# Gathers six ahead instead of three, four PSUM banks for the last shared down products, and moved stores, in a two-layer transformer with routed experts

## What was changed

In the routed stage of layer 1 the gathered rows have eight buffers in place of four, each with a semaphore of its own, and the gather of expert g+6, not g+3, stands before the scatter-add of expert g-1. In the shared stage of layer 1 the four last down products go to banks 6, 0, 1 and 2 and no longer wait for a copy; VectorE, behind its table of slots, adds them from PSUM to the residual, in place of ScalarE's copy and GpSimd's add. The store of the last 512 of these rows to `sums[0]` is issued by ScalarE at the start of the routed stage. At the end of both attentions the store of the last 512 rows is issued by SyncE at the start of the next stage.

```diff
@@ -208,7 +208,7 @@
...
                 sp.dma_start(raw[:, :, :], io["wo_t"].rearrange("(b p) n -> p b n", p=P)).then_inc(s_wo, 16)
-                for c in range(NC):
+                for c in range(NC - 1):
                     sp.wait_ge(s_ln, TC * (c + 1))
...
@@ -602,6 +602,8 @@
...
             def _(sp):
+                sp.dma_start(k.rows.rearrange("(c j p) d -> c p j d", p=P, j=TC)[NC - 1],
+                             k.x[:, (NC - 1) * TC:NC * TC, :]).then_inc(k.s_rows, 16)
                 sp.dma_start(wa_raw[:, :, :], io["wa"].rearrange("(b p) n -> p b n", p=P)).then_inc(s_wa, 16)
...
@@ -1951,6 +1953,8 @@
...
         s_share, s_shared = sem("shares_made"), sem("shares_stored")
+        s_last = sem("last_residual")
+        last_bank = [bank[6], bank[0], bank[1], bank[2]]
         NU = 2 * NC
...
@@ -1967,6 +1971,8 @@
...
             def _(sp):
+                sp.dma_start(k.rows1.rearrange("(c j p) d -> c p j d", p=P, j=TC)[NC - 1, :, :, 0:D],
+                             k.x[:, (NC - 1) * TC:NC * TC, :]).then_inc(k.s_rows, 16)
                 sp.dma_start(gw_raw[:, :, :], io["gate_w"].rearrange("(b p) n -> p b n", p=P)).then_inc(s_gw, 16)
...
@@ -2021,6 +2027,8 @@
...
                 def down(c):
+                    if c == NC - 1:
+                        return
                     if c == 0:
...
@@ -2079,11 +2087,12 @@
...
                     for i in range(4 * c, 4 * c + 4):
-                        if i:
+                        if i and i <= NT - TC:
                             pe.wait_ge(s_ys, i)
+                        out = last_bank[i - NT + TC] if c == NC - 1 else bank[6]
                         t = slice(i % 4 * P, (i % 4 + 1) * P)
                         for f in range(2):
-                            mm = mm3(pe, bank[6][:, :], h_hi[:, f, t], h_lo[:, f, t], w2_hi[:, f, :], w2_lo[:, f, :],
+                            mm = mm3(pe, out[:, :], h_hi[:, f, t], h_lo[:, f, t], w2_hi[:, f, :], w2_lo[:, f, :],
                                      f == 0, f == 1)
...
@@ -2302,6 +2313,12 @@
...
                 table()
+                vec.wait_ge(k.s_rows, 2 * 16 * NC)
+                for j in range(TC):
+                    i = NT - TC + j
+                    vec.wait_ge(s_dn, i + 1)
+                    vec.tensor_tensor(k.x[:, i, :], last_bank[j][:, :], k.x[:, i, :], ALU.add).then_inc(s_last, 1)
+                vec.wait_ge(s_last, TC)
 
...
@@ -2316,7 +2333,7 @@
...
         mine = lambda p: slice(2 * (p % 2), 2 + p % 2)
-        xg = four("xg", [CAP, D + E1])
+        xg = [k.sb(f"e1_xg{p}", [CAP, D + E1], F32, ctx) for p in range(U)]
         xt_hi, xt_lo = two("xt_hi", [P, KD * CAP], F32R), two("xt_lo", [P, KD * CAP], F32R)
...
@@ -2328,9 +2345,9 @@
...
         s_v = [a for a in [k.sem(f"e1_down_loaded{q}") for q in range(U // 2)] for _ in range(2)]
-        s_g = [k.sem(f"e1_rows_gathered{p}") for p in range(NX)] * (U // NX)
+        s_g = [k.sem(f"e1_rows_gathered{p}") for p in range(U)]
         s_zero, s_wt = sem("hidden_zeroed"), sem("weights_kept")
-        gathered = lambda h, p: 16 * (U // NX * h + p // NX + 1)
+        gathered = lambda h, p: 16 * (h + 1)
         s_y = [sem(f"results_added{a}") for a in range(2)]
...
@@ -2366,9 +2383,9 @@
...
                     e = U * h + p
-                    if past(h, p, NX):
+                    if past(h, p, U):
                         pool.wait_ge(s_g[p], gathered(h, p) - 16)
-                        pool.wait_ge(s_wt, e - NX + 1)
+                        pool.wait_ge(s_wt, e - U + 1)
                     pool.indirect_dma_start(xg[p][:, :], None, k.rows1, bass.IndirectOffsetOnAxis(k.token_of[:, e:e + 1], 0)
...
@@ -2382,9 +2399,9 @@
...
                 pool.wait_ge(k.s_sums1, 16 * (NC + 2))
-                for g in range(-3, E1 + 1):
-                    if g + 3 < E1:
-                        gather((g + 3) // U, (g + 3) % U)
+                for g in range(-6, E1 + 1):
+                    if g + 6 < E1:
+                        gather((g + 6) // U, (g + 6) % U)
                     if g >= 1:
...
@@ -2438,6 +2455,8 @@
...
             def _(act):
+                act.dma_start(k.sums[0][T - CH:T, :].rearrange("(j p) d -> p j d", p=P), k.x[:, NT - TC:NT, :]).then_inc(k.s_sums0, 16)
+
                 def turned_hi(h, p):
...
```

## What the kernel has to compute

```python
# layer 1, after attention: x [2048, 512], E = 64 experts, K = 6 of them for each token, F = 192
def _routed_moe(x, topk_w, topk_ids, w_gate, w_up, w_down):
    ...                                   # buf: the rows of each expert, CAP slots
    h = silu(einsum('ech,ehf->ecf', buf, w_gate)) * einsum('ech,ehf->ecf', buf, w_up)
    out = einsum('ecf,efh->ech', h, w_down)
    ...
    return segment_sum(gathered * w, tok, num_segments=Tn)
topk_w, topk_ids = _grouped_topk(x @ gate_w, bias)
y = _routed_moe(x, topk_w, topk_ids, w_gate, w_up, w_down)
shared = silu(x @ ws_gate) * (x @ ws_up) @ ws_down
x = layernorm(x + y + shared)
```

## Baseline

| | |
|---|---|
| time, median of 3 runs | 1724.35 us (1722.8 to 1729.11) |
| profiled execution, its own time | 1738.41 us |
| span of the profile | 1736.7 us |
| granted TensorE clock, mean | 0.895 |
| TensorE busy | 1436.6 us (83%) |
| VectorE busy | 1058.2 us (61%) |
| ScalarE busy | 702.6 us (40%) |
| GpSimd busy | 615.7 us (35%) |
| DMA moved | 239.25 MB, mean 138 GB/s |

### Its profile

The page is one execution under the profiler, slowest core; times in us unless marked ns, Lnnn a source line. Parts: engine busy times, 40 slices in busy tenths (PEclk is TensorE's granted clock), DMA queues, the critical chain, the costliest instruction groups (busy, mean ns, idle before and its releaser), DMA issues. The chain is left out here.

```text
span 1736.7 us, 23451 instructions
## 1 busy us (share of the span) xinstructions
PE 1436.6 (83%) x8185; PEld 1218.3 (70%) x8186; DVE 1058.2 (61%) x1833; ACT 702.6 (40%) x1127; POOL 615.7 (35%) x611
## 2 busy tenths in 40 slices
PE   6999679996999999728997899958795888888870
PEld 5787567764999999627996888846574666666650
DVE  4788655324676676457864566745722666666666
ACT  3121041001556666414454444414122666666650
POOL 1455500001322222044644233311642555655544
PEclk8999889998999999959998899978785889988895
DMA  4000130002888888442100000023116999998947
GB/s 152 1 1 25 57 92 1 1 0 84 254 285 285 269 286 286 143 136 61 49 13 7 26 1 26 25 77 127 37 49 233 325 290 294 295 295 274 282 77 290
DMA packets 112519, 239.25 MB, mean 138 GB/s; under 512 B 13481, under 2 KB 48297, under 8 KB 112443
## 3 DMA queue, kind: packets, MB, share of 16 engines
q1 hardware_dynamic: 85227, 170.60, 28.2%
q0 software_dynamic: 18784, 51.39, 11.6%
q10 hardware_dynamic: 8432, 16.25, 2.4%
HBM read 187.49 MB, written 50.72 MB: 137 GB/s over the span
## 5 line engine op out<-in xcount | busy, mean ns | idle before, releaser
L66 PE MATMUL bank<-e_xt_hi,e_w_hi 128*128 128x256 f32 x496 | 143.0, 288 | 0.0
L2380 POOL DMA_INDIRECT sums<-e_y,r_target_of x64 | 92.2, 1440 | 138.0 <-ACT e_y L2477 110.2
L68 PE MATMUL bank<-e_xt_hi,e_w_lo 128*128 128x256 f32 x496 | 140.3, 283 | 0.0
L67 PE MATMUL bank<-e_xt_lo,e_w_hi 128*128 128x256 f32 x496 | 140.2, 283 | 0.0
L1047 POOL COPY e_index<-r_token_of 128x2 int32 (+1 forms) x31 | 8.1, 260 | 369.9 <-POOLq L602 203.3
L1148 DVE TENSOR_TENSOR e_w_lo<-e_raw,e_w_hi 128x2048 fp32r<-128x2048 f32 x31 | 71.1, 2292 | 85.2 <-ACT e_w_hi L1105 85.2
L2487 DVE TENSOR_TENSOR e_w_lo<-e_w_raw,e_w_hi 128x1536 fp32r<-128x1536 f32 x56 | 98.4, 1758 | 37.8 <-ACT e_w_hi L2451 29.7
L2372 POOL DMA_INDIRECT e_xg<-rows,r_token_of x64 | 110.3, 1724 | 27.7 <-issue 18.9
L66 PE MATMUL bank<-e_w_hi,e_xt_hi 128*96 128x384 f32 x256 | 98.7, 385 | 1.7 <-DVE e_w_lo L2487 1.7
L67 PE MATMUL bank<-e_w_lo,e_xt_hi 128*96 128x384 f32 x256 | 94.4, 369 | 0.0
L68 PE MATMUL bank<-e_w_hi,e_xt_lo 128*96 128x384 f32 x256 | 94.3, 368 | 0.0
(11 more groups left out here) (454 smaller groups left out, 4804.4 us busy)
## 6 DMA issues: line engine op xcount, KB each, us to landing
e_w_raw<-in_w_gate_up SPq DMA_DIRECT2D x56, 768.0 KB, 7.5
e_raw<-in_rw SPq DMA_DIRECT2D x62, 512.0 KB
e_w_raw<-in_w_down SPq DMA_DIRECT2D x32, 768.0 KB, 5.5
e_raw<-in_rg SPq DMA_DIRECT2D x31, 512.0 KB
results<-e_y ACTq DMA_DIRECT2D x31, 512.0 KB, 5.2
rows<-resid SPq DMA_DIRECT2D x8, 1024.0 KB, 4.3
r_w_first<-in_w_gate_up SPq DMA_DIRECT2D x8, 768.0 KB
resid<-in_x SPq DMA_DIRECT2D x4, 1024.0 KB, 13.1
```

The source lines that it names most:

```text
L66: pe.matmul(out, a_hi, b_hi, start=start, stop=False)
L67: pe.matmul(out, a_hi, b_lo, start=False, stop=False)
L68: return pe.matmul(out, a_lo, b_hi, start=False, stop=stop)
L2380: pool.indirect_dma_start(k.sums[p % 2], bass.IndirectOffsetOnAxis(k.target_of[:, e:e + 1], 0), y[p][:, :], None, compute_op=ALU.add).then ...
```

## Timing with the edit

The kernel now needs 3.0% less time.

The changed kernel took 1673.76 us (median of 4 runs, 1672.29 to 1677.97) against 1723.57 us before (1718.19 to 1729.11): a ratio of 0.9703, 95% interval 0.9671 to 0.9735, or about 50 us less. (A ratio given with an interval is not exactly the quotient of the two medians.) It is faster, and by more than the 31 us that were forecast; the time lies inside the range of 1672 to 1713 us, near its lower end.

What follows compares the result with a forecast made beforehand. The prediction took DMA engines, busy 0.93, to bound each routed expert near 5.2 us, with weights loaded ahead allowing 5.1. It summed 1724 - 28 (routed experts) - 3 (shared stage's end) = 1693 us, 1672 to 1713 us in 8 of 10 cases.

Steps and rivals of the forecast that it cites:

- the 31 us that were forecast: Whole kernel: 28 us saved in layer 1's routed stage and 3 us at its shared stage's end, giving 1693 us.
- Which wait goes: Layer 1's routed stage: TensorE's 61.2 us in 16 waits for gathered rows should nearly vanish with gathers six ahead.
- How much of it comes back: Layer 1's routed stage: experts fall from 5.59 to 5.1 us each, saving 28 us over 56 experts, not 61.
- the sum: Whole kernel: 1724 - 28 - 3 = 1693 us, with 0 us for the moved row stores.
- The end of the shared stage: Layer 1, last four down products: four banks save 4 us, the store gives 1 us back, 3 us saved.
- The moved row stores: End of both attentions: the two moved stores change the order of issue but not the transfers, 0 us.
- The other side: Routed stage: DMA engines truly limit, scatter-adds and store slow as waits shrink, about 1722 us; within 0.5% had chance 0.12.

## Review

### Why the prediction was right in its direction and short in its size

The main cause of the 50 us: with the gathers three experts ahead, TensorE stood still for gathered rows in the routed stage of layer 1, and its clock often fell with such a pause; both end with the longer lead. With the gathers alone changed the kernel took 1679.70 us against 1729.64 (ratio 0.9729, 0.9692 to 0.9766), with all the rest alone 1726.41 us (0.9985, 0.9954 to 1.0015).

- **Which wait goes.** The prediction put the gain on the gathers: three ahead have little more than two experts of lead, TensorE waits 61.2 us for them in 16 waits, and six ahead should end nearly all of these. Right, but for the first: the longest wait, 13.8 us, stood at the stage's start, and it is 20.4 of the 21.2 us that are left. Three was short by little: the longest of the 13 waits in the steady stretch was 3.7 us, and one more expert of lead gives 4.4 us. Four ahead was enough, at 1675.68 us. It was the order of issue that held the gathers back: in the kernel before GpSimd waited for a free buffer only once, 4.5 us at the stage's start; the further buffers are what a longer lead needs.

- **How much of it comes back.** This is the term that was mis-sized: 28 us, from a floor of 0.93 x 5.59 = 5.2 us for an expert because the DMA engines were 0.93 busy; I took 5.1 us. Measured were 4.43 us. The step that failed is the reading of a DMA share of 0.93 as that much of a fixed capacity. In the changed kernel the same column stands at 1.05, with 344 GB/s moved against 288, so a share of 1.00 in this view was not the end of what the engines could do. Three things lie between the two figures, as estimates from the rows of experts 3 to 55: the share rose from 0.92 to 1.05 (5.59 x 0.92 / 1.05 = 4.9 us); the stretch moved 79.4 MB instead of 84.0, since more of its weights had been loaded ahead (4.6 us); and a share of 1.00 stood for 344 / 1.05 = 328 GB/s instead of 288 / 0.92 = 313 (4.4 us). The trace of before held a warning: the first 40 us of its routed stage, with more weight loads in the mix, stood at a share of 1.03 and 373 GB/s.

- **What the sum left out.** The prediction priced only the waits. From expert 3 to expert 55 TensorE's idle time fell by 39.4 us, and its busy time for the same matmuls by another 20.6 us, because the granted clock went from 0.90 to 1.00. In the profiled execution of the kernel before the clock fell to 0.50, which of the two levels is 1.2 GHz, in or right behind 13 of the 14 waits of its 64 experts after the start, for 3.5 to 7.5 us each time; these waits were 3.0 to 3.7 us long. The Trainium skill, "TensorE: Matmul & The Clock Gate", section "HAM oscillation — how this bites in real kernels", describes such a loop, in which a DMA wait lets the clock fall and each round starts slow, and counts the loss by the slow clock beside the waits. By that page a removed DMA wait gives more than its own length, and the trace agrees: 39.4 + 20.6 us. Not every round starts slow here, though: in the execution of the kernel with only the rest of the change the clock fell with 6 of 21 such waits. There, near the kernel's median, the 64 experts had 40.2 us more idle time than after the change and 7.5 us more busy time, 47.7 us in all, which is near the 50 us of the medians. The share of the clock so changes from one execution to another: in 13 timings of the kernel before the mean granted clock of an execution lay between 0.892, at 1738.66 us, and 0.907, at 1722.07 us.

- **The end of the shared stage.** Predicted were 4 us saved by the four banks and 1 us given back by the store, 3 us in all. The direction of both was right, their sizes were not. From the first of the last four products to the last residual add it took 1318.34 - 1302.62 = 15.7 us before, and 1309.56 - 1300.71 = 8.9 us after, 6.9 us less. Some 2.4 us of these (an estimate, 12 matmuls by 0.2 us) were again the clock, which was not in the sum: the last 12 of the 24 matmuls started 0.23 us apart, where before all started 0.43 us apart. The store landed 12.0 us after its issue instead of 5.0, 7.0 us more, since ScalarE now issues it together with SyncE's weight loads, where SyncE used to issue it ahead of them. The Trainium skill says in "DMA: Bandwidth & Descriptors", section "Issuing engines are not separate DMA queues", that DMAs started by different engines share the same 16 DMA engines and interleave; the 12.0 us agree with it. The two sizes cancel, and the kernel with only these parts and the moved row stores showed no gain, at 1726.41 us.

- **What would come next there.** With the first gathers taken from behind that store the first expert was done 9.8 us earlier, and the kernel still took 1675.29 us: ScalarE then waited nine times for weights, and 7.4 us of it were gone by the last expert. So the forecast that the DMA engines set a limit seems sound in kind, with the limit not at 5.2 us for an expert; no run changed the transfers alone. An estimate: the routed stage moves 102.46 MB in both kernels, which at the 344 GB/s of the changed one are 298 us, and its stage took 311.8 us up to the last scatter-add. TensorE's own work lies near too: it was busy for 220.39 of the 230.52 us from expert 3 to expert 55, or 96%.

- **The moved row stores.** They were put at 0 us. The kernel with them and the four banks, but without the gathers, was the same as before within 0.5%; their part was not measured by itself.

- **The other side.** The strongest rival, that gathers only queue for full DMA engines and the time stays at 1722 us, did not come: the gathers with a longer lead were no longer waited for, at 344 GB/s instead of 288.

### What to carry to other kernels

When an engine waits for a transfer that is issued a fixed number of steps ahead, compare the length of the single waits with the length of one step: a shortfall under one step goes with one more step of lead. Price a pause of TensorE with the slow matmuls behind it too, by comparing the busy time of the same matmuls, and not only the idle time. A DMA share near 0.9 does not yet show that the transfers bind; look for another stretch of the trace with a higher rate, and for waits on the bulk loads themselves.

### What the runs showed of the hardware that was not expected

The DMA share of the profile's windows stayed at 1.05 for 230 us, at 344 GB/s, where 0.92 had moved 288 GB/s of much the same mix. With another mix a like share stands for another rate, as in the first 40 us of the routed stage of the kernel before:

```profile
1320.00:1360.00 40.00, 23.14 (x113) 18.89 (x114) 19.63 (x31) 19.16 (x29) 14.75 (x11) 0.73 1.03 373
```

And pauses of nearly the same total cost different amounts: with gathers three ahead the mean granted clock of the 64 experts was 0.91 in an execution of the kernel before and 0.97 in one of the kernel with all of the change but the gathers, at 56.8 and 54.8 us of idle time, and the same 1485 matmuls were busy for 284.9 and 270.4 us. The clock fell 13 times in the first and 6 times in the second. The length of a wait alone did not decide it: in the second a wait of 2.1 us was followed by a fall, and one of 3.2 us was not. The traces do not show what does. The first of the two, the kernel before over all 64 experts:

```profile
1344.52:1686.22 341.70, 284.92 (x1485) 230.67 (x1483) 230.16 (x370) 226.68 (x372) 196.35 (x123) 0.91 0.88 272
```

With its DMA share at 0.88 it is also the longest of the three kernels' stretches (341.70, 325.23 and 277.57 us) over the same experts.
